# Last sample of the convolutions and start of the forward transform: order and amount of loads, stores and scale arithmetic

**Trace summary.** How to read it: one execution, slowest core, us unless ns; L and a number is a source line. 1 busy time by engine, 2 the same in 40 slices (tenths; PEclk the granted TensorE clock), 3 DMA queues, 4 the chain that set the end, 5 groups by cost and what they waited for, 6 DMA issues and landing times. The chain is left out here.

```text
span 4563.3 us, 121171 instructions
## 1 busy us (share of the span) xinstructions
PE 4290.7 (94%) x40114; PEld 2692.3 (59%) x40114; DVE 2746.9 (60%) x4426; ACT 3289.3 (72%) x6225; POOL 1805.4 (40%) x2099
## 2 busy tenths in 40 slices
PE   4999999999999999999999999999578877999999
PEld 2555555555555555555555555555477777888887
DVE  4555555565555655555555555655589965665555
ACT  3888888888888888888888888888588876333333
POOL 4465564655556465564655556465200000000000
PEclk9999999999999999999999999999799988999999
DMA  5877787787787777877787787777899978999999
GB/s 145 195 186 182 192 199 179 187 196 179 182 194 185 193 186 183 194 198 177 186 194 181 182 195 185 193 184 184 285 353 344 345 278 347 396 404 408 407 405 386
DMA packets 676836, 1092.21 MB, mean 239 GB/s; under 512 B 117521, under 2 KB 548401, under 8 KB 616561
## 3 DMA queue, kind: packets, MB, share of 16 engines
q1 hardware_dynamic: 675952, 1090.82, 83.0%
q10 hardware_dynamic: 768, 0.26, 0.0%
HBM read 763.44 MB, written 327.43 MB: 239 GB/s over the span
## 5 line engine op out<-in xcount | busy, mean ns | idle before, releaser
L370 PE MATMUL bank<-ring_B,w_now 128*64 128x512 f16 (+1 forms) x14283 | 3081.2, 376 | 50.3 <-ACT ring_B L312 23.9
L370 PE MATMUL bank<-ring_A,w_now 128*64 128x512 f16 (+1 forms) x14283 | 3081.8, 376 | 0.0
L370 PEld LDWEIGHTS bank<-ring_B,w_now 128*64 128x64 f16 x14283 | 1541.9, 109 | 1477.6 <-issue 45.3
L370 PEld LDWEIGHTS bank<-ring_A,w_now 128*64 128x64 f16 x14283 | 1541.7, 109 | 26.1
L593 DVE SCALAR_TENSOR_TENSOR ring_A<-bank,ring_A 128x512 f16<-128x512 f32 (+1 forms) x1027 | 696.6, 678 | 1125.1 <-ACT ring_A L438 1112.8
L308 ACT COPY ring_B<-ring_A 64x516 f32<-64x516 f32 x1590 | 988.2, 622 | 517.0 <-DVE ring_A L593 434.1
L310 ACT COPY ring_B<-ring_A 64x516 f32<-64x516 f32 x1059 | 658.5, 622 | 12.2
L743 POOL TENSOR_TENSOR ring_A<-xn,ring_A 128x512 f16<-128x512 f32 x515 | 582.7, 1131 | 94.5 <-POOL xn L741 93.9
L438 ACT ACTIVATE ring_A<-bank 128x512 f16<-128x512 f32 (+1 forms) x1027 | 598.3, 583 | 18.8 <-PE bank L370 14.5
L1469 DVE SCALAR_TENSOR_TENSOR i_ot<-i_ob,i_bias_bc,i_xt 128x512 f32<-128x512 f32 x512 | 363.7, 747 | 288.2 <-DMA i_xt<-x 177.3
L1414 PE MATMUL i_ob<-i_back,i_u 128*128 128x256 f32 x2048 | 528.3, 380 | 7.7 <-ACT i_u L1440 4.4
(11 more groups left out here) (160 smaller groups left out, 4459.9 us busy)
## 6 DMA issues: line engine op xcount, KB each, us to landing
f_xt<-x SPq DMA_DIRECT2D x128, 1024.0 KB, 7.1
i_xt<-x SPq DMA_DIRECT2D x128, 1024.0 KB, 16.2
out<-i_ot SPq DMA_DIRECT2D x128, 1024.0 KB, 14.1
st_in_A<-in_x SPq DMA_DIRECT2D x65, 1024.0 KB, 7.4
st_in_B<-in_x SPq DMA_DIRECT2D x65, 1024.0 KB, 7.7
x_in_A<-in_x SPq DMA_DIRECT2D x324, 192.0 KB, 3.9
res_A<-in_x SPq DMA_DIRECT2D x324, 192.0 KB, 5.2
res_B<-in_x SPq DMA_DIRECT2D x324, 192.0 KB, 5.0
```

Of the source, the lines that this page charges most:

```text
L370: last = nc.tensor.matmul(dst[64 * half:64 * half + 64, 0:nb * IMG], w_now[n][:, w, 64 * dx:64 * dx + 64], r[side][:, kind, s0:s0 + nb, dx ...
```

**Timings so far.**

| what | before |
|---|---|
| median of 3 runs | 4566.07 us (4565.12 to 4571.3) |
| the profiled execution | 4565.17 us, span 4563.3 us |
| busy share PE, DVE, ACT, POOL | 94%, 60%, 72%, 40% |
| forward transform's first SyncE issue | 3231.36 us from the span's start |
| mean granted clock of the execution | 0.984 |

**Task.**

```python
# x: (16, 32, 256, 256) float32
x = x + _L0_conv_ref(_gn(x), w_c1, w_c2, weight1, weight2, weight3)   # three 3x3 convolutions, weights mixed per sample
x = x + _L1_conv_ref(_gn(x), weight, bias)                            # spectral convolution

def _gn(v, G=16, eps=1e-5):
    m, s = mean and variance of each group of channels of each sample
    return (v - m) / sqrt(s + eps)

def _L1_conv_ref(x, weight, bias):
    X = dht2d(x); Xr = flip_periodic(X)          # 2D Hartley transform, 64x64 middle modes kept
    x_even, x_odd = (Xc + Xrc) * 0.5, (Xc - Xrc) * 0.5
    total = einsum('bixy,ioxy->boxy', x_even, weight) + einsum('bixy,ioxy->boxy', x_odd, flip_periodic(weight))
    return dht2d(pad(total), is_inverse=True) + bias
```

**Change tried.** In the convolutions, the last sample is written out of the loop (`last`), and there the loads of x, of the residual and of the statistics for samples after it are left out (the load of buffer C stays). In every sample, the first four of the eight stores of turned weights are issued before the store of buffer A of step 9, and the last four after the store of B of step 10; before, all eight came behind both stores and the loads that follow them. In the forward transform, the constants are loaded in two pieces, the first one small, and the part that only the inverse uses is not loaded; the chain is split so that the forward's scale is made first and the scale back later; the four loads of the weights of the mixing's first chunk are issued right behind the first four loads of x1, and only the other four remain with the second sample.

```diff
@@ build_convs, SyncE
-            for half in range(2):
-                with sp.Fori(half * S // 2, (half + 1) * S // 2) as s:
+            def sample(s, half, last):
...
+                def store_turned(i, made):
+                    sp.wait_ge(turned, made)
+                    at = half if i == 0 else 1 - half
                     for j in range(ROWS):
+                        sp.dma_start(turned_d[bass.ds(r0 + j, 1), i, at]..., w_cols[i][j * C:(j + 1) * C]...).then_inc(turned_out, 16)
+
+                sp.wait_ge(stat_read, s * 8 + 8)
+                sp.sem_inc(passed, 1)
+                store_turned(0, s * 8 + 5)
+                for g, buf, done in ((1, "A", 9), (2, "B", 10)):
+                    sp.wait_ge(x1_ready, n0 + (3 * done + 1) + 1)
+                    store_out(buf, s, 6 * done - 4)
+                    if last:
+                        continue
+                    load_x(buf, nxt, 6 * g, 6)
+                    load_res(buf, nxt, 6 * g - 4)
+                    load_stat(buf, nxt2, g - 1)
+                store_turned(1, s * 8 + 9)
+                sp.wait_ge(x1_ready, n0 + NCH + 1)
+                for q in range(Q):
+                    b, n = edge(q)[1]
+                    sp.dma_start(shifted(x1s, s, q, 62 + b, n), out["D"]...).then_inc(stored["D"], 16)
+
+            with sp.Fori(0, S // 2) as s:
+                sample(s, 0, False)
+            with sp.Fori(S // 2, S - 1) as s:
+                sample(s, 1, False)
+            sample(S - 1, 1, True)
@@ build_forward, SyncE
-            sp.dma_start(cst[:], spec).then_inc(here, 16)
+            sp.dma_start(cst[:, OFF_GROUP:NSPEC], spec[:, OFF_GROUP:NSPEC]).then_inc(here, 16)
             sp.dma_start(mv[:], stats_d).then_inc(here, 16)
+            sp.dma_start(cst[:, 0:OFF_BACK], spec[:, 0:OFF_BACK]).then_inc(waves_here, 16)
...
             for g in range(NX):
                 load(0, g)
+            for t in range(4):
+                some_weights(0, t)
...
-                    if isinstance(s, int) and s == 1:
-                        some_weights(g)
+                    if isinstance(s, int) and s == 1 and g >= 4:
+                        some_weights(1, g - 4)
@@ build_forward, VectorE (the waves' casts are taken out ahead of `pw`)
+            def scales_up():
+                dve.wait_ge(pch, 1)
+                link(nc.vector.tensor_scalar(gm[:, 0], root[:], XSCALE, None, ALU.mult))
+                nc.vector.tensor_tensor(spread[:, 0], bc(0), pb, ALU.mult).then_inc(sp_ready, 1)
+                dve.wait_ge(waves_here, 16)
+                along = cst[:, 0:2 * NH].rearrange("p (a k) -> p a k", a=2)
+                link(nc.vector.tensor_copy(wave[:, 0], along))
+                nc.vector.tensor_tensor(wave[:, 1], along, wave[:, 0], ALU.subtract).then_inc(waves_ready, 1)
+                dve.wait_ge(pw, 3)
+                link(nc.vector.tensor_copy(norm[:, 0]..., bs[0][:, 0:S * C]))
+
+            def scales_back():
+                dve.wait_ge(pch, 2)
+                ...  # three small operations on gm[:, 1]
+                nc.vector.tensor_tensor(spread[:, 1], bc(1), pb, ALU.mult).then_inc(sp_ready, 1)
+
+            def take_scales_back():
+                dve.wait_ge(pw, 4)
+                ...  # norm[:, 1] and the eight pieces of rsq
+                last.then_inc(norm_ready, 1)
...
-            dve.wait_ge(norm_ready, 1)
+            scales_up()
             take_scale(0, 0)
-            for g in range(2):
-                for j in range(2):
-                    lo(g, j, g, 0)
+            scales_back()
+            for j in range(2):
+                lo(0, j, 0, 0)
+            take_scales_back()
+            for j in range(2):
+                lo(1, j, 1, 0)
@@ build_forward, GpSimd
-            nc.gpsimd.tensor_tensor(gm[:, 1], dev[:], expo[:], ALU.pow).then_inc(pch, 1)
             nc.gpsimd.tensor_tensor(root[:], raw[:], expo[:], ALU.pow).then_inc(pch, 1)
+            nc.gpsimd.tensor_tensor(gm[:, 1], dev[:], expo[:], ALU.pow).then_inc(pch, 1)
@@ build_forward, ScalarE (norm_ready is waited for behind the first three hi)
-            act.wait_ge(norm_ready, 1)
             act.wait_ge(now_ready, 1)
             for g in range(3):
                 hi(g, g, 1, 0)
+            act.wait_ge(norm_ready, 1)
```

More of the change, by code:

```diff
@@ L227, in _ @@
             load_first(0, 1 % S)
-            for half in range(2):
-                with sp.Fori(half * S // 2, (half + 1) * S // 2) as s:
-                    nxt = sp.snap((s + 1) % S)
-                    n0 = sp.snap(s * NCH)
-                    sp.wait_ge(turned, s * 8 + 1)
-                    for j in range(ROWS):
[L234 to L284, removed]
@@ new lines, in sample @@
+            def sample(s, half, last):
+                snap = (lambda v: v) if last else sp.snap
+                nxt = snap((s + 1) % S)
+                n0 = snap(s * NCH)
+                sp.wait_ge(turned, s * 8 + 1)
+                for j in range(ROWS):
+                    y = snap((s * -ROWS + (3 * M // 2 - j)) % (M // 2) + M // 2) if half else s * ROWS + j
+                    sp.dma_start(w_rows[j * C:(j + 1) * C, :, 0:M], mode_w[:, :, bass.ds(y, 1), :].rearrange("i o a x -> i o (a x)")
+                                 ).then_inc(rows_here, 16)
+                with sp.Fori(0, 3) as i:
+                    ni = snap(n0 + i * 6)
+                    for k, buf in ((0, "A"), (1, "B")):
+                        g = 1 + k
+                        sp.wait_ge(x1_ready, ni + (3 * g + 1) + 1)
+                        store_out(buf, s, i * 12 + (6 * g - 4))
+                        sp.wait_ge(lo_ready[0], ni + (3 * g + 3) + 1)
+                        load_x(buf, s, i * 12 + 6 * (g + 2), 6)
+                        load_res(buf, s, i * 12 + (6 * (g + 2) - 4))
+                        sp.wait_ge(stat_read, s * 8 + i * 2 + (k + 1))
+                        load_stat(buf, nxt, i * 2 + (g + 1))
+                for g, buf in ((7, "A"), (8, "B")):
+                    sp.wait_ge(x1_ready, n0 + (3 * g + 1) + 1)
+                    store_out(buf, s, 6 * g - 4)
+                    sp.wait_ge(lo_ready[0], n0 + (3 * g + 3) + 1)
+                    load_x(buf, s, 6 * (g + 2), 6 if g == 7 else 4)
+                    load_res(buf, s, 6 * (g + 2) - 4)
+                    if g == 7:
+                        for q in range(Q):
+                            b, n = edge(q)[0]
+                            sp.dma_start(shifted(x1s, s, q, b, n), out["C"][q * C:(q + 1) * C, b:b + n, :]).then_inc(stored["C"], 16)
+                        for q in range(Q):
+                            b, n = edge(q)[1]
+                            sp.dma_start(res["D"][q * C:(q + 1) * C, b:b + n, :], shifted(xs, s, q, 62 + b, n)).then_inc(res_here["D"], 16)
+                        load_c(nxt)
+                nxt2 = snap((s + 2) % S)
+                r0 = snap(s * ROWS - half * (M // 2)) if half else s * ROWS
+                def store_turned(i, made):
+                    sp.wait_ge(turned, made)
+                    at = half if i == 0 else 1 - half
+                    for j in range(ROWS):
+                        sp.dma_start(turned_d[bass.ds(r0 + j, 1), i, at].rearrange("a i x -> (a i) x"),
+                                     w_cols[i][j * C:(j + 1) * C].rearrange("p x o -> p (x o)")).then_inc(turned_out, 16)
+                sp.wait_ge(stat_read, s * 8 + 8)
[11 more added lines that the diff above has]
+                sp.wait_ge(x1_ready, n0 + NCH + 1)
+                for q in range(Q):
+                    b, n = edge(q)[1]
+                    sp.dma_start(shifted(x1s, s, q, 62 + b, n), out["D"][q * C:(q + 1) * C, b:b + n, :]).then_inc(stored["D"], 16)
@@ L290, in _ @@
                 if k != "D":
-                    sp.wait_ge(x_here[k], 64 * (n * S + 1))
-                sp.wait_ge(res_here[k], 64 * (n * S + (k != "D")))
+                    sp.wait_ge(x_here[k], 64 * (n * S + (k == "C")))
+                sp.wait_ge(res_here[k], 64 * (n * S + (k == "C")))
                 if k in "AB":
-                    sp.wait_ge(st_here[k], 16 * (4 * S + 1))
+                    sp.wait_ge(st_here[k], 16 * 4 * S)
             sp.wait_ge(stored_stats, 16)
@@ L914, in build_forward @@
         f_out = [sem(f"f_out{i}") for i in range(2)]
-        mid_ps, mid_ready, mid_out, w_here = (
-            sem(n) for n in ("mid_ps", "mid_ready", "mid_out", "w_here"))
+        mid_ps, mid_ready, mid_out, w_here, waves_here, waves_ready = (
+            sem(n) for n in ("mid_ps", "mid_ready", "mid_out", "w_here", "waves_here", "waves_ready"))
         block = ctx.enter_context(nc.Block())
@@ L922, in _, with some_weights @@
         def _(sp):
-            sp.dma_start(cst[:], spec).then_inc(here, 16)
+            sp.dma_start(cst[:, OFF_GROUP:NSPEC], spec[:, OFF_GROUP:NSPEC]).then_inc(here, 16)
             sp.dma_start(mv[:], stats_d).then_inc(here, 16)
+            sp.dma_start(cst[:, 0:OFF_BACK], spec[:, 0:OFF_BACK]).then_inc(waves_here, 16)
```

(37 more changed lines are left out.)

**Effect.** Run time stayed within half a per cent, down by 0.45%.

| what | before | after |
|---|---|---|
| median | 4565.93 us (4561.84 to 4571.3, 6 runs) | 4547.76 us (4535.59 to 4552.12, 6 runs) |
| ratio of the two | | 0.9955, 95% interval 0.9944 to 0.9966 |
| the profiled execution | 4565.17 us, span 4563.3 | 4548.35 us, span 4546.5 |
| forward's first issue | 3231.36 us | 3222.34 us |
| mixing's first issue | 3713.55 us | 3690.45 us |

The kernel is faster by 18.2 us in the medians, and by 20.5 us as the ratio has it (0.0045 of 4565.9, interval 15.5 to 25.6).

What follows compares the result with a forecast made beforehand. Bound by a serial chain of last stores, landing, small loads and scale arithmetic, then by VectorE or the weight-sharing DMA queue. Gains 5 + 1.3 + 6 + 8, about 20 us, gave 4546 us, 8 in 10 between 4538 and 4554.

Steps and rivals of the forecast that it cites:

- The end of the convolutions: Passage into the forward: with the queue nearly empty, the last stores issue and land quicker, about 5 us gained.
- The turned stores' new place: Loop of samples: the first turned stores only move into idle time of the queue, gaining nothing.
- The constants: Start of the forward: smaller first constants bring the statistics in about 1.3 us earlier.
- The chain of scales: Forward's start: deferred scale-back work brings first lo about 8.5 us sooner; about 2.5 us return between groups 0 and 1; net 6.
- The early weights: Forward: half the weights, 4 MB, about 10 us of transfer, moves to where the queue would idle; 8 us gained.
- The way to the other side: Early weights delay the fifth x1 load beyond the chain's gain; turned stores delay buffer A's store 1 us per sample; 4578 us.

**Why the prediction was right, and which of its steps failed.**

The forecast was 4546 us (4538 to 4554); measured were 4547.76 us, a ratio of 0.9955 (0.9944 to 0.9966), faster. **The main cause: the passage between the stages lost the queue's backlog at its start and its idle time behind it.** The distances here run from VectorE's copy of the last statistics of the convolutions to its first copy of TensorE's result for the 17th group of the forward transform, where all loads of the mixing's weights are through; the change brought it from 105.8 to 84.4 us. With the end of the convolutions put back as it was (surplus loads, late stores of turned weights), 7.7 us of the gain went. With the scale chain whole and all eight weight loads in the second sample again, 10.4 us went. That is 18.1 of the 21.4 us; for the other 3.3 there are the split constants, which no run put back, and the scatter of single executions.

The sum of the forecast, 20.3 us, was near that 21.4, but by errors that cancel, which is luck:

- *The end of the convolutions, 5 us forecast: too small.* From the copy of the last statistics to the forward's first issue it was 9.7 us before and 2.2 after, 7.5 less. With surplus loads and late turned stores put back it was 8.8 us, 6.5 of them one wait for the last stores of x1 (0.5 us in the changed kernel).
- *The turned stores' new place, nothing forecast: true only beside the other edit.* With them alone put back nothing changed (84.1 us to the 17th group against 84.4). With the surplus loads back, their old place cost 4.3 us more (92.1 against 87.7).
- *The constants, 1.3 us: about 0.6 short.* From the forward's first issue to VectorE's copy of the group means 4.9 us before, 3.0 after. This holds the smaller load and the two casts that no longer stand ahead of that copy; no run parts them.
- *The chain of scales, 8.5 us to the first low part, 2.5 us given back, 6 net: this step failed.* The durations were right: from the means' copy to the first low part 18.9 us before and 10.4 after, and the deferred operations between the first two groups took 2.5. But the 6 us were taken as if VectorE set what follows. With the chain alone made whole again, the first low part came 7.8 us later, the 17th group only 1.8, and the mixing no later at all. With the short chain VectorE is through the first four groups sooner and then waits for the fifth load of x1, which stands behind four weight loads: ScalarE waited 9.4 us for it with the short chain and 3.3 us with the whole one. With the weight loads in the second sample the short chain was worth 3.3 us at the 17th group, not 6 either: there ScalarE waited for the first load of x1 behind them, 5.5 us with the short chain and 3.3 with the whole one.
- *The early weights, 8 us: right in size.* With all eight weight loads back in the second sample and nothing else undone, the 17th group came 7.1 us later and the mixing 5.3; with the chain whole in both kernels, the 17th group 8.7 later. Before, the queue moved 8 GB/s for 12 us, since all four buffers were full until the first low part ended; the early weights fill that.
- *The way to the other side, about 4578 us, did not come.* The early weights do delay the fifth load, but cost less by it than they give. A microsecond in each of 16 samples for the earlier turned stores was not seen: the convolutions' last statistics were copied at 3220.2 us with the new place and at 3218.9 with the old one, while kernels with the same convolutions scatter from 3216.6 to 3224.8. The 4578 us don't follow from the parts named either: 16 us alone on 4566 make 4582.

The chain and the weights live on the same 12 us: a short chain shortens the queue's idle time, early weights use it. Undone together they cost 10.4 us at the 17th group, where 14 had been added up. That they hide each other is seen in the sum of the two alone, 8.9 us; its size, 1.6 us here, is no larger than what stretches without any edit differ by.

The Trainium skill, "DMA: Bandwidth & Descriptors", section "Queues, rings and completion order", has the descriptors of one issuing engine consumed in ring order on each of the DMA engines. The trace agrees: the fifth load, issued at 3238.28 us behind four weight loads, was awaited until 3253.05, 14.8 us; in the kernel with the weight loads in the second sample it was issued at 3237.33 into a queue that had moved nothing for 2 us, and ScalarE went on at 3243.45, 6.1 us later.

What stays open: the profiled execution of the changed kernel reached the inverse 25.8 us sooner and ended only 16.8 us sooner. Of the 25.8 us, 2.7 lie in the mixing, which no edit touched (155.1 us before, 152.4 after, 150.3 to 153.2 in the six other kernels); no run says why. Its inverse took 703.6 us against 694.7, but in the six kernels with parts of the change undone, none of which touches the inverse, it took 690.1 to 701.6, with no order in it. That speaks for scatter; the inverse itself was not tried.

**What to carry to other kernels.**

Between two stages, look at the queue before the arithmetic: what stands in it ahead of the last stores that the next stage waits for, and where it idles because all buffers are full. Two gains that both live on the same idle stretch don't add; ask of a shortened chain what its consumer will wait for next. Where untouched stages scatter by more than the terms, compare distances between two events of the stage itself, and take each at two marks: what differs between the marks is the scatter.

**What was not expected of the hardware.**

The first of the eight weight loads comes in three pieces, 512 KB into 64 partitions and twice 256 KB into 32. After the change they follow the first four loads of x1, and there the rate falls to 213 GB/s for 5.2 us (1.1 MB) with the DMA engines shown busy at a share of 0.99, against 377 GB/s before and 418 behind. In the kernel with all weight loads in the second sample these pieces are issued from 3251.7 us on, and the rate falls behind that instead, to 219 GB/s from 3256 to 3260 us at a share of 1.02. At 418 the 1 MB would have taken 2.5 us: about 2.7 us of the fifth load's delay would come from the pieces. That is an estimate from these rows; no run had this load in one piece. The Trainium skill, "SBUF — State Buffer", section "Door 1: The DMA port swizzle", says that the rate depends on how many of 16 ports the partitions reach, and that partitions 0 to 63 and 64 to 127 lie on different halves of them; a piece on 32 or 64 partitions would then get half of the rate. The 213 against 418 GB/s measured here agree.
